# A graph layer's head: x turned by VectorE in 32 x 32 blocks, projection on row strips, first slots in two parts

**Profiler page.** How to read it: one execution, slowest core, us unless ns; L and a number is a source line. 1 busy time by engine, 2 the same in 40 slices (tenths; PEclk the granted TensorE clock), 3 DMA queues, 4 the chain that set the end, 5 groups by cost and what they waited for, 6 DMA issues and landing times.

```text
span 1027.2 us, 9104 instructions
## 1 busy us (share of the span) xinstructions
PE 1002.7 (98%) x3301; PEld 442.8 (43%) x3301; DVE 928.4 (90%) x458; ACT 928.8 (90%) x482; POOL 809.9 (79%) x1075
## 2 busy tenths in 40 slices
PE   7899999999999999999999999999999999999995
PEld 5644344444444444444444444444444444444432
DVE  0789999898999989899999989999898999989992
ACT  5699998989899898989989898998989899899993
POOL 3767988899898889989887897888798788878301
PEclk9899999999999999999999999999999999999998
DMA  9978988979799897979988897988889798888601
GB/s 275 347 253 299 321 299 272 304 261 324 254 318 308 271 303 264 320 253 315 308 273 291 278 319 247 316 285 288 292 271 311 257 320 287 281 293 288 209 1 32
DMA packets 169247, 282.57 MB, mean 275 GB/s; under 512 B 83056, under 2 KB 102128, under 8 KB 169200
## 3 DMA queue, kind: packets, MB, share of 16 engines
q0 software_dynamic: 147456, 269.03, 78.2%
q1 hardware_dynamic: 21168, 12.73, 4.3%
q10 hardware_dynamic: 576, 0.20, 0.1%
HBM read 277.17 MB, written 4.19 MB: 274 GB/s over the span
## 4 chain that ended last, share of the span: by engine, by line
PE 85%; DVE 7%; issue 3%; DMA 2%; ACT 1%; POOL 1%; SPq 0%; POOLq 0%
PE acc L533 79%; PE work L522 6%; DVE t_tiles L329 4%; DVE a_tiles L320 3%; DMA g_sb<-in_x 1%; POOL a_tiles L623 1%; DMA a_tiles<-in_adj 1%; ACT t_tiles L409 1%; PE acc L541 1%; ACT a_tiles L387 0%; DVE a_tiles L322 0%; SPq L249 0%; DVE stats L299 0%; DVE y_sb L294 0%; SPq L252 0%
## 5 line engine op out<-in xcount | busy, mean ns | idle before, releaser
L533 PE MATMUL acc<-t_tiles,g_sb 128*128 128x512 f32 x2048 | 897.0, 596 | 2.7 <-ACT t_tiles L409 2.6
L623 POOL DMA_DIRECT2D a_tiles<-in_adj x1024 | 748.5, 739 | 157.9 <-DVE t_tiles L329 89.3
L329 DVE STREAM_TRANSPOSE t_tiles<-a_tiles 128x4096 f32<-128x4096 f32 x128 | 568.1, 4438 | 42.8 <-ACT a_tiles L387 42.7
L533 PEld LDWEIGHTS acc<-t_tiles,g_sb 128*128 128x128 f32 x2048 | 384.2, 190 | 492.5 <-issue 483.2
L409 ACT ACTIVATE t_tiles<-t_tiles 128x4096 f32<-128x4096 f32 x128 | 461.9, 3608 | 62.3 <-DVE t_tiles L329 61.7
L387 ACT ACTIVATE a_tiles<-a_tiles 128x4096 f32<-128x4096 f32 x105 | 378.7, 3607 | 0.0
L322 DVE TENSOR_SCALAR a_tiles<-a_tiles 128x4096 f32<-128x4096 f32 x105 | 237.1, 2258 | 0.0
L320 DVE SCALAR_TENSOR_TENSOR a_tiles<-a_tiles 128x4096 f32<-128x4096 f32 x23 | 100.9, 4385 | 32.7 <-DMA a_tiles<-in_adj 32.7
L522 PE MATMUL work<-a_tiles,fold_bf 128*32 128x512 bf16 x960 | 66.2, 394 | 2.7 <-issue 2.7
L601 POOL TENSOR_TENSOR o_sb<-y_sb,mean 128x512 f32<-128x512 f32 x15 | 29.4, 1961 | 39.1 <-DVE var_eps L314 38.8
L522 PEld LDWEIGHTS work<-a_tiles,fold_bf 128*32 128x32 bf16 x960 | 20.0, 95 | 54.1 <-issue 39.2
(11 more groups left out here) (45 smaller groups left out, 110.6 us busy)
## 6 DMA issues: line engine op xcount, KB each, us to landing
a_tiles<-in_adj POOLq DMA_DIRECT2D x1024, 256.0 KB, 4.8
x_sb<-in_x SPq DMA_DIRECT2D x16, 256.0 KB, 3.0
out_dram<-o_sb SPq DMA_DIRECT2D x16, 256.0 KB, 2.6
g_sb<-in_x SPq DMA_DIRECT2D x4, 256.0 KB, 4.9
eye_sb<-in_eye ACTq DMA_DIRECT2D x1, 64.0 KB, 3.4
wp_sb<-in_L_gnn_W_proj ACTq DMA_DIRECT2D x1, 64.0 KB, 4.0
wg_sb<-in_L_gnn_W_gcn ACTq DMA_DIRECT2D x1, 64.0 KB, 5.5
same_row_sb<-in_same_row SPq DMA_DIRECT2D x1, 64.0 KB, 3.1
```

The costliest lines, as they stand in the source:

```text
L329: V.transpose(t_tiles[:, k % T_RING, :].rearrange("p (b i r) -> p i b r", i=STRIPS, r=32), a_chunk(k).rearrange("p i (b r) -> p i b r", r= ...
L533: ins = T.matmul(acc[:, g % 2, :], g_sb[:, c, b, :], t_tiles[:, k % T_RING, b * GROUP:(b + 1) * GROUP], start=(c == 0 and b == 0), stop=(c ...
L623: pool.dma_start(a_tiles[32 * q + j:32 * q + 32:4, n % A_RING, :, :], strips[j::4, :, at:at + RUN]).then_inc(a_loaded[n % A_RING], 16)
```

**Starting point.**

| what | value |
|---|---|
| time, median of 3 runs | 1028.83 us (1028.29 to 1029.08) |
| profiled execution, its span | 1029.0 us, 1027.2 us |
| busy: PE, DVE, ACT, POOL | 1002.7, 928.4, 928.8, 809.9 us |
| first adj transfer issued by GpSimd | 16.07 us |
| first work of VectorE on adj | 32.73 us |
| granted TensorE clock, 35 to 45 us, and 45 to 50 us | 1.00, 0.61 |
| third chunk's product begins | 67.93 us |
| a fold of one slot in the steady part | 1.02 us |
| 16 fp32 products of 128 x 512 (32 records) in the steady part | 13.93 us, 0.87 each |
| VectorE's turn of a chunk (128 x 4096) | 4.44 us |
| first turn of x on TensorE | 4.70 us |
| the last product of g ends | 48.20 us |

**Task.**

```python
# x: 8192 x 128, adj: 8192 x 8192, both float32; simlar is adj
sim = jnp.tanh(adj * adj)
filt = sim * (adj > 0)
# keep the 350 largest of each row (a row with fewer non-zeros keeps them all)
new_adj = top_k_kept(filt, 350)
h2 = jnp.tanh(x @ W_proj + b_proj)
feat = relu(new_adj @ (h2 @ W_gcn) + b_gcn)
out = layernorm(x + feat)
```

**Change tried.** VectorE turns each quarter of x (2048 rows) in 32 x 32 blocks, in one instruction, so that a quarter of the 128 features lies on each strip of 32 partitions for one of four groups of blocks. The projection is then 16 products of 32 rows by 512 columns for each quarter, four on each row strip, and each strip adds up in a bank of its own; the turns on TensorE and their copies on ScalarE go. x is loaded with 2 KB runs for each partition. g gets three banks where it had two. GpSimd starts on adj when the first quarter of x has landed. The first two slots of adj are loaded in two parts of 256 rows, and chunks 0, 1 and 2 are squared (all by VectorE), turned and filtered in such parts; the tanh of chunk 0 now follows the last copy of g, and the fold of slot 0 follows product 0.

```diff
-HEAD = 2
-FIRST_TANH = 19
+HEAD = 3
+G_BANKS = 3
...
+        x_t = t_tiles[:, T_RING - 2, :].rearrange("p (s b n) -> p s b n", s=2, b=4)
+        wp_sb = y_sb[:, :].rearrange("p (b e) -> p b e", b=4)
+        g_banks = (acc[:, 1, :], work[:, 4, :], work[:, 5, :])
...
+            for w in range(WIDES):
+                rows = x[w * WIDE:(w + 1) * WIDE, :].rearrange("(p a t) d -> a p t d", a=4, t=TILES)
+                for a in range(4):
+                    sp.dma_start(x_all[:, w, a * TILES:(a + 1) * TILES, :], rows[a]).then_inc(x_wide_loaded[w], 16)
...
+            def turn_x(w):
+                dve.wait_ge(x_wide_loaded[w], 64)
+                if w >= 2:
+                    dve.wait_ge(pre_ready, 4 * (w - 1))
+                V.transpose(x_t[:, w % 2, :, :].rearrange("p b (r t) -> p t b r", t=4 * TILES),
+                            x_all[:, w, :, :].rearrange("p t (b c) -> p t b c", c=32)).then_inc(x_turned, 1)
...
+            def first_half(k):
+                a = a_chunk(k)[:, FIRST, :]
+                dve.wait_ge(a_half_loaded[k // 2], 256)
+                V.scalar_tensor_tensor(a, a, 0.0, a, ALU.max, ALU.mult).then_inc(squared_half, 1)
+                dve.wait_ge(squared_half, k + 1)
+                dve.wait_ge(used, k + 1)
+                if k == T_RING - 2:
+                    dve.wait_ge(pre_ready, X_STEPS)
+                turn_strips(k, FIRST).then_inc(turned_half, 1)
+
+            def second_half(k):
+                a = a_chunk(k)[:, SECOND, :]
+                dve.wait_ge(a_loaded[k // 2], 256)
+                V.scalar_tensor_tensor(a, a, 0.0, a, ALU.max, ALU.mult).then_inc(squared_v, 1)
+                dve.wait_ge(squared_v, k + 1)
+                turn_strips(k, SECOND).then_inc(turned, 1)
 
             dve.sem_inc(y_ready, 2)
-            for k in range(ALL):
+            for w in range(WIDES - 1):
+                turn_x(w)
+            first_half(0)
+            turn_x(WIDES - 1)
+            first_half(1)
+            dve.wait_ge(consts_loaded, 64)
+            V.tensor_copy(fold_bf[:, :], fold_sb[:, :]).then_inc(fold_ready, 1)
+            second_half(0)
+            second_half(1)
+            first_half(2)
+            square(3)
+            second_half(2)
+            turn(3)
...
+            def filter_half(k, part, done):
+                act.wait_ge(done, k + 1)
+                t = t_tiles[:, k, :].rearrange("p (b i r) -> p b i r", i=STRIPS, r=32)[:, :, part, :]
+                return S.activation(t, t, ACT.Tanh)
...
+            def tanh_h2(w):
+                if w == 0:
+                    act.wait_ge(proj_loaded, 80)
+                if w >= 2:
+                    act.wait_ge(g_ready, 4 * (w - 1))
+                for q in range(4):
+                    act.wait_ge(pre_ready, 4 * w + q + 1)
+                    S.activation(h2_t[:, w % 2, :, q, :], work[:, q, :].rearrange("p (m r) -> p m r", r=32),
                                  ACT.Tanh, bias=bp_sb[:, :]).then_inc(h2_ready, 1)
...
+            tanh_h2(0)
+            for w in range(1, WIDES):
+                tanh_h2(w)
+                copy_g(w - 1)
+            copy_g(WIDES - 1)
+            for k in range(HEAD - 1):
+                filter_half(k, FIRST, turned_half)
+            for k in range(HEAD - 1):
+                filter_half(k, SECOND, turned).then_inc(filtered, 1)
+            filter_half(HEAD - 1, FIRST, turned_half)
             act.wait_ge(consts_loaded, 64)
...
+            def project(w):
+                pe.wait_ge(x_turned, w + 1)
+                if w == 0:
+                    pe.wait_ge(proj_loaded, 80)
+                else:
+                    pe.wait_ge(h2_ready, 4 * w)
+                for b in range(4):
+                    for q in range(4):
+                        rows = slice(32 * q, 32 * q + 32)
+                        ins = T.matmul(work[:, q, :], wp_sb[rows, b, :], x_t[rows, w % 2, b, :],
+                                       start=(b == 0), stop=(b == 3))
+                        if b == 3:
+                            ins.then_inc(pre_ready, 1)
+
+            def make_g(w):
...
+                pe.wait_ge(h2_ready, 4 * w + 4)
+                for n in range(4):
+                    m = 4 * w + n
+                    if m >= G_BANKS:
+                        pe.wait_ge(g_copied, m - G_BANKS + 1)
...
+            project(0)
+            for w in range(1, WIDES):
+                project(w)
+                make_g(w - 1)
+            make_g(WIDES - 1)
...
-            pe.wait_ge(fold_ready, 1)
             for k in range(ALL):
                 g, c = divmod(k, CHUNKS)
+                if k == 1:
+                    multiply(0)
+                    pe.wait_ge(fold_ready, 1)
                 if k % 2 == 1 and k < LAST:
                     fold_slot(k // 2)
-                if 1 <= k < CHUNKS:
+                if 2 <= k < CHUNKS:
                     multiply(k - 1)
...
-                if n < 2:
-                    pool.wait_ge(x_wide_loaded[n + 1], 16)
+                if n == 0:
+                    pool.wait_ge(x_wide_loaded[0], 64)
...
+                for part, done in (((FIRST, a_half_loaded[n]), (SECOND, a_loaded[n])) if n < PARTED
+                                   else ((BOTH, a_loaded[n % A_RING]),)):
```

More of the change, by code:

```diff
@@ L23 @@
 STRIPS = GROUP // 32
+PARTED = 2
+FIRST, SECOND, BOTH = slice(0, STRIPS // 2), slice(STRIPS // 2, STRIPS), slice(0, STRIPS)
 A_RING = 3
@@ L28 @@
 ON_VECTOR = 8
-PRE_BEHIND, G_BEHIND = 2, 7
-HEAD = 2
-FIRST_TANH = 19
+HEAD = 3
+G_BANKS = 3
 LEAD = 2
@@ L72, in build @@
         fold_bf = sb("fold_bf", [D, FOLDS], BF16)
-        wp_sb = sb("wp_sb", [D, D])
         wg_sb = sb("wg_sb", [D, D])
@@ L92, in build @@
         x_all = g_sb[:, :, :, :].rearrange("p (w u) b d -> p w (u b) d", u=2)
-        x_t = (feat, y_sb, o_sb, x_sb)
+        x_t = t_tiles[:, T_RING - 2, :].rearrange("p (s b n) -> p s b n", s=2, b=4)
+        wp_sb = y_sb[:, :].rearrange("p (b e) -> p b e", b=4)
         h2_t = t_tiles[:, T_RING - 1, :].rearrange("p (s m q r) -> p s m q r", s=2, q=4, r=32)
@@ L98, in build @@
         work = ctx.enter_context(nc.psum_tensor("work", [D, 6, GROUP], F32))
+        g_banks = (acc[:, 1, :], work[:, 4, :], work[:, 5, :])
         eye_loaded = sem("eye_loaded")
-        weights_loaded = sem("weights_loaded")
+        proj_loaded = sem("proj_loaded")
+        gcn_loaded = sem("gcn_loaded")
         consts_loaded = sem("consts_loaded")
[L104 to L107, removed]
+        x_wide_loaded = [sem(f"x_wide_loaded{w}") for w in range(WIDES)]
+        x_turned = sem("x_turned")
         pre_ready = sem("pre_ready")
@@ L112, in build @@
         half_set = sem("half_set")
+        a_half_loaded = [sem(f"a_half_loaded{n}") for n in range(PARTED)]
+        squared_half = sem("squared_half")
+        turned_half = sem("turned_half")
         a_loaded = [sem(f"a_loaded{s}") for s in range(A_RING)]
@@ L256, in _ @@
                 sp.dma_start(dst, src).then_inc(consts_loaded, 16)
-            sp.wait_ge(pre_ready, X_STEPS)
             for g in range(GROUPS):
@@ L317, in square @@
                 a = a_chunk(k)
+                if k // 2 < PARTED:
+                    dve.wait_ge(a_half_loaded[k // 2], 256)
                 dve.wait_ge(a_loaded[k // 2 % A_RING], 256 * (k // 2 // A_RING + 1))
@@ L326, in turn @@
                 dve.wait_ge(used, k + 1)
+                if k == T_RING - 2:
+                    dve.wait_ge(pre_ready, X_STEPS)
                 if k == T_RING - 1:
                     dve.wait_ge(g_ready, X_STEPS)
-                V.transpose(t_tiles[:, k % T_RING, :].rearrange("p (b i r) -> p i b r", i=STRIPS, r=32),
-                            a_chunk(k).rearrange("p i (b r) -> p i b r", r=32)).then_inc(turned, 1)
-            dve.sem_inc(y_ready, 2)
-            for k in range(ALL):
+                turn_strips(k, BOTH).then_inc(turned, 1)
@@ new lines, in turn_strips @@
+            def turn_strips(k, part):
+                return V.transpose(t_tiles[:, k % T_RING, :].rearrange("p (b i r) -> p i b r", i=STRIPS, r=32)[:, part],
+                                   a_chunk(k)[:, part, :].rearrange("p i (b r) -> p i b r", r=32))
+            def first_half(k):
+                a = a_chunk(k)[:, FIRST, :]
+                dve.wait_ge(a_half_loaded[k // 2], 256)
+                V.scalar_tensor_tensor(a, a, 0.0, a, ALU.max, ALU.mult).then_inc(squared_half, 1)
+                dve.wait_ge(squared_half, k + 1)
+                dve.wait_ge(used, k + 1)
+                if k == T_RING - 2:
+                    dve.wait_ge(pre_ready, X_STEPS)
+                turn_strips(k, FIRST).then_inc(turned_half, 1)
@@ L334, in _ @@
+            dve.wait_ge(consts_loaded, 64)
[6 more added lines that the diff above has]
+            turn(3)
+            for k in range(2 * PARTED, ALL):
                 g, c = divmod(k, CHUNKS)
                 square(k)
[L336 to L340, removed]
+                if k > 2 * PARTED:
@@ L378, in _ @@
```

(46 more changed lines are left out.)

**Effect.** The edit cost 1.1% of the run time.

The changed kernel takes 1040.62 us (median of 4 runs, 1039.37 to 1041.31), beside 1028.95 us for the kernel before on the same chip: a ratio of 1.011, with a 95% interval of 1.0097 to 1.0122. That is 11.7 us slower. The profiled execution took 1040.9 us, its span is 1039.1 us (before: 1027.2 us).

What follows compares the result with a forecast made beforehand. TensorE was taken as the bound. Last g at 47.5 us, plus 0.8 and 5.4 to product 0, about 3 for low clock and 16.0 for two products and folds, gave 72.7 us, 4.8 later: 1033 us, range 1025.5 to 1041.

Steps and rivals of the forecast that it cites:

- TensorE is the bound: From the third chunk's product at 67.93 us TensorE hardly stops; when it can run products 0, 1 and two folds gapless counts.
- The row strips run side by side: Projection: if four strips run together, a quarter of x costs 3.5 us; 16 sets of turns, some 9.6 us, leave TensorE.
- g would be ready at 47.5 us: Making of g: 8 + 30 + 3.5 + 3 + 3 is about 47.5 us for the last g, near 48.2 before.
- The forecast low clock of the first projections: First projection, starting near 8 us: it runs slow, as the first turns did, for 3.5 us more.
- the wait for four tanh ahead of the second projection: Second projection: it waits for four tanh of 0.69 us, 3 us of idle on TensorE.
- The waits of each quarter's fourth g product for a copy: Making of g: in three quarters the fourth g product waits for a copy behind four tanh, about 1 us each.
- Three half tanh stand between the last copy and product 0: Before product 0: three half tanh of 1.8 us, 5.4 us, follow the last copy; product 0 would start at 53.7 us.
- The idle before product 0 brings the low clock: Product 0: TensorE is idle 6 us before it, and running slow afterwards costs about 3 us more.
- Product 2 would begin at 72.7 us: Start of product 2: two products and two folds, 16.0 us, end at 72.7 us instead of 67.9, 4.8 us later.
- the forecast distance: From product 2 on: the kernel stays 4.8 us later than before.
- The other case: Without low clock or tanh waits in the projection: g at 41 us, product 0 at 47, about 1024.5 us; faster 0.24.

**Why the prediction held in direction, and came out too small.**

The main cause: the changed kernel takes 1040.62 us and the one before 1028.95 because two steps in the order of the first chunks now stand on the path to TensorE's first long unbroken run. The tanh of chunk 0 comes after the last copy of g, and the fold of slot 0 comes behind the product of chunk 0. With both put back (the tanh as two halves ahead of the last copies of g), and the new making of g kept, it took 1028.06 us. With the fold alone put back it took 1033.02 us, with the tanh alone 1031.97 us. The orders need the rest of the change to cost anything: moved alone in the kernel before, they gave 1028.73 us. Under these orders the last copy of g ends at 51.04 us in the changed kernel and at 43.83 us with the old making of g.

The change was forecast at 4 us and measured at 11.7. The measured time lies 0.4 us inside the upper end of the forecast range (1041 us), and no sum of the prediction leads there, so that it lies inside is luck.

- **TensorE is the bound, what counts is its start, and VectorE and ScalarE keep ahead.** Half right. Of 11.9 us of span, 11.86 us are there when product 9 begins, at 134.94 us, and the distance stays to the end; TensorE's busy sum even fell, by 2.8 us. But VectorE and ScalarE don't keep ahead: in front of product 7 TensorE waits for the square of chunk 9, 1.92 us before the change and 4.12 us after it.
- **The row strips run side by side and spare TensorE work.** Right: 3.71 us for a quarter of x, 3.5 forecast.
- **g would be ready at 47.5 us.** Mis-sized: 50.4 us. The first projection began at 11.86 us and not at 8, and that is 3.9 us late. The data of the first quarter came at 8.19 us, and the turn took 3.63 us for 2048 elements per partition, which I took as half of a chunk's 4.44 us. This turn writes elements 64 bytes apart; the half chunk turn, which writes 32 in a row, took 2.31 us. The Trainium skill, page "SBUF — State Buffer", section Door 1: The DMA port swizzle, says that each access to a new 16-byte line costs extra. The difference of 1.3 us agrees with it in direction; no run here changed the stride alone. Then ScalarE's table load of 1.28 us, which had been over at 4.25 us before, came at 17.76 us between the first projection and the first tanh. The forecast low clock of the first projections was there (5.83 and 5.41 us for what later takes 3.71). So was the wait for four tanh ahead of the second projection, 3.94 us with 3 forecast. The waits of each quarter's fourth g product for a copy, forecast at 1 us for each of three quarters, were smaller: from its first g product to the next projection a quarter with this wait took 4.1 to 4.2 us, and the last quarter's four products, without it, ended 3.7 us after they began.
- **Three half tanh stand between the last copy and product 0.** Right: 5.4 us forecast, and from the end of the last copy, 51.04 us, to product 0 it was 5.5 us. Moving two of them into ScalarE's idle stretches of 3.09 us let product 0 start 4.3 us earlier.
- **The idle before product 0 brings the low clock, about 3 us.** It came, at 2.0 us: after 6.17 us of idle the product took 9.07 us; after 0.73 us of idle it took 7.11 us.
- **Product 2 would begin at 72.7 us, 4.8 us late, and the rest would follow at that distance.** The start was forecast 2.1 us too early (it was 74.75 us). That the rest follows at that distance is the step that failed. It left out what the fold of slot 0 sets free: the buffer of slot 0 can't be filled with slot 3 before it. Behind product 0, that fold ended at 66.7 us. GpSimd waited 10.97 us for it, the DMA engines moved 10 GB/s from 60 to 66 us, and VectorE stood 6.75 us for slot 3. The square of chunk 9 follows the cut of slot 3's first chunk by 26 us in every kernel measured, so it came 9.1 us late, at the one place where TensorE has no product to run instead. There the late square (2.20 us) and the low clock behind it (2.79 us) made 5.0 us more. With only the fold put back ahead of product 0, the wait and the gap were both gone. That run shows the forecast distance failing the other way too: product 2 began 6.4 us later than before the change, and the kernel was only 4.1 us slower, since the old gap of 1.92 us was used up.
- **The other case, faster by a g at 41 us.** It needed a projection that neither starts slow nor waits on tanh; the first two took 5.83 and 5.41 us, and TensorE waited 3.94 us between them.

Why the same two orders are free in the kernel before: with them alone it took 1028.73 us, beside 1029.13 for the kernel before in the same series. Its g was ready earlier (the last copy ended at 43.83 us), one whole tanh of 3.6 us stood where three halves of 1.8 us do, so product 0 began at 47.48 us and not at 56.57. Product 2 waited for its own tanh in any case, until 67.8 us, and slot 3, issued 5 us later, still came in time for VectorE at 77.11 us. The 1.9 us of gap before product 7 took up the rest. How much of the difference is the later g and how much the three halves was not run apart. An order is free as long as something else ends the wait; the change took that cover away. The changed kernel's late g and its late start of slot 3 met with no slack.

What this also shows: without the two orders, the new making of g with its parts was neither a loss nor a gain worth the name. With both orders put back the kernel was 0.9 us faster than the one before (ratio 0.9987, 0.9978 to 0.9997), and its own ten times spread over 1.6 us. With whole chunks and the new making of g it took 1032.37 us, 2.4 parts in a thousand slower. 1.7 us of that (in span) is the later square of chunk 9; the upper of two groups of its times, 1.7 us above the lower, stays unexplained.

**What to carry to other kernels.**

- When a step moves back in an engine's program, ask what it sets free as well as what it delays. Here a 1 us fold held back 4 MB of transfers; GpSimd, VectorE and ScalarE passed the delay on, and its price showed 45 us later as a gap on TensorE itself.
- Find the place where the bound engine next has nothing to fall back on, and compare which chain arrives there last. Two delays that meet there don't add: restored singly they gave 7.6 and 8.7 us, together 12.6.
- Idle time of a support engine (here two stretches of 3.09 us on ScalarE) is the place for work that would otherwise stand before the first product.

**What the hardware showed that was not expected.**

- A gap can cost TensorE more than its length. After 1.92, 1.50, 1.18 or 0.37 us of idle before the fold of slot 4, the next two products took 13.93 us; after 2.44 us they took 15.63 us, after 4.12 us 15.92 us. The granted clock was 0.50 in the four microseconds behind the longest of these gaps, that is 1.2 of 2.4 GHz. Length alone doesn't decide: with only the two orders moved in the kernel before, 1.90 us of idle before product 2 were followed by 15.70 us for two products, with a granted clock of 0.76 from 66 to 72 us.
- Transfers of half the size cost GpSimd nearly as much each: 70 issues in 39.22 us in the changed kernel, most of them of 128 KB (0.56 us each), and 48 of 256 KB in 28.52 us before (0.59 us each). From 30 to 45 us the changed kernel, its GpSimd issuing throughout, moved 235 to 254 GB/s; the new making of g with whole loads moved 346 to 351 GB/s in the same stretch, and the kernel before 341 to 351.
